# One kept row buffer instead of two: the normalised rows alone in device memory, and sixteen more gathers from the output

### Which function is being tuned?

```python
x = x + conv_scan(ln(x), W0)              # 64 image rows in sequence, each from the row before
t = x + two_of_eight_experts(ln(x))       # per token
x = t + conv_scan(ln(t), W1)              # called x3 below
h = ln(x)                                 # the normalised rows, "hat"
logits = h @ gate_w.T + gate_b            # 32 experts
probs = softmax(logits, axis=tokens)      # over the 8192 tokens of an image
vals, idx = top_k(probs, 8)               # 8 tokens for each of 32 experts and 8 images
pooled = sum_k h[idx] * vals              # rows of h are gathered
y = expert_mlp(pooled)                    # 32 experts, gelu
x[idx] += y * vals                        # scatter-add into the result
```

### What was edited?

The kept buffer holds the normalised rows alone, 64 channels to a token. The two stores of x into it are dropped, and with them the wait for them ahead of `add_x3`. The two stores of hat in 256-byte runs become one store in runs of 512 bytes (two neighbouring tokens). In the tail the 16 gathers fetch hat rows alone, 256 bytes each, and 16 further gathers fetch the x rows from the output; they stand on GpSimd's queue between the first 16 and the `same_before` products. VectorE waits for all of them ahead of its last loop.

```diff
@@ -58,7 +58,6 @@
 PART_AT = [PART_PAIRS[n] * J + K8 * n for n in range(3)]
 PART_END = [PART_PAIRS[n + 1] * J + K8 * n for n in range(3)]
 PART_BATCHES = ({20 + b: (b,) for b in range(B)}, {30 + n: (2 * n, 2 * n + 1) for n in range(B // 2)})
-ROW = 2 * C
 
 
 def build(nc, x, conv0_w, router_w, router_b, expert_w, expert_b, conv1_w, gate_w, gate_b,
@@ -76,8 +75,8 @@
         out_pairs = out.rearrange("b (q h) (j p) c -> q (h j) b (p c)", h=2, p=2)
         out_rows = out.rearrange("b h w c -> (b h w) c")
 
-        kept = nc.dram_tensor("kept_rows", (B, H, W, ROW), F32, kind="Internal").ap()
-        kept_pairs = kept.rearrange("b (q h) (j p) c -> q (h j) b p c", h=2, p=2)
+        kept = nc.dram_tensor("kept_hat", (B, H, W, C), F32, kind="Internal").ap()
+        kept_pairs = kept.rearrange("b (q h) (j p) c -> q (h j) b (p c)", h=2, p=2)
         kept_rows = kept.rearrange("b h w c -> (b h w) c")
 
 
@@ -170,8 +169,8 @@
         w2_sb = pair_tiles[:, 8:12, :].rearrange("p a n -> p (a n)").rearrange("p (e a o) -> p e a o", e=E2, a=2)
         cmp = [tiles.rearrange("p a n -> p (a n)").rearrange("p (g a c) -> p g a c", g=BG, a=NCAND)
                for tiles in (pair_tiles[:, 12:14, :], pair_tiles[:, 14:16, :], hat_tiles[:, 0:2, :])]
-        sel_rows = hat_tiles[:, 2:4, :].rearrange("p a n -> p (a n)").rearrange("p (s c) -> p s c", c=ROW)
-        x_sel, hat_sel, new_rows = sel_rows[:, :, 0:C], sel_rows[:, :, C:ROW], hat3
+        x_sel, hat_sel = [hat_tiles[:, 2 + n, :].rearrange("p (s c) -> p s c", c=C) for n in range(2)]
+        new_rows = hat3
         pooled_t = pair_tiles[0:C + 1, 16, :].rearrange("p (e b) -> p e b", e=E2)
         pooled, moe = [z_half[2][:, n * BG * C:(n + 1) * BG * C].rearrange("p (g c) -> p g c", g=BG) for n in range(2)]
         moe_t = z_half[1][0:C, 0:B * E2].rearrange("p (b e) -> p b e", b=B)
@@ -225,7 +224,6 @@
 
         s_x_loaded = [sem(f"s_x_loaded{n}") for n in range(2)]
         s_stored = [sem(f"s_stored{n}") for n in range(2)]
-        s_kept_x = [sem(f"s_kept_x{n}") for n in range(2)]
         s_kept_hat = sem("s_kept_hat")
         s_sum = [sem(f"s_sum{l}") for l in range(5)]
         s_mean = [sem(f"s_mean{l}") for l in range(5)]
@@ -260,7 +258,7 @@
         s_tv = sem("s_tv")
         s_shift, s_texp = sem("s_shift"), sem("s_texp")
         s_sel, s_pool = sem("s_sel"), sem("s_pool")
-        s_gathered = [sem(f"s_gathered{g}") for g in range(BG)]
+        s_gathered, s_x_gathered = [sem(f"s_gathered{g}") for g in range(BG)], sem("s_x_gathered")
         s_early_ix, s_early_neg, s_early_sum = sem("s_early_ix"), sem("s_early_neg"), sem("s_early_sum")
         s_early_step, s_rescale = sem("s_early_step"), sem("s_rescale")
         s_pool_tr, s_pool_t = sem("s_pool_tr"), sem("s_pool_t")
@@ -357,9 +355,6 @@
                 if runs(q):
                     sp.wait_ge(s_x3, 2 * (q + 1))
                     sp.dma_start(out_pairs[q], x3_t[n][:, :, :]).then_inc(s_stored[n], 16)
-                    for p in range(2):
-                        sp.dma_start(kept_pairs[q][:, :, p, 0:C], x3_t[n][:, :, C * p:C * p + C]
-                                     ).then_inc(s_kept_x[n], 16)
                 q, n = t, par
                 if runs(q) and not (isinstance(q, int) and q == 0):
                     wait(sp, s_x1, 2 * (q - 1))
@@ -367,8 +362,8 @@
                 q = t - L_LOGIT
                 if runs(q):
                     sp.wait_ge(s_hat[3], q + 1)
-                    for p in range(2):
-                        sp.dma_start(kept_pairs[q][:, :, p, C:ROW], hat3[:, p::2, :]).then_inc(s_kept_hat, 16)
+                    sp.dma_start(kept_pairs[q], hat3[:, :, :].rearrange("p (b f) c -> p b (f c)", f=2)
+                                 ).then_inc(s_kept_hat, 16)
 
             all_iterations(iteration)
 
@@ -417,7 +412,7 @@
                 back = 1 if l % 2 else 2
                 wait(gp, tr_sem, per * (q + 1 - back))
                 if l == 3:
-                    wait(gp, s_kept_hat, 32 * q)
+                    wait(gp, s_kept_hat, 16 * q)
                 gp.tensor_tensor(ln_out(l, n), tok(ln_source(l, n)), spread_over(ln_mean[l][:, :], C),
                                  ALU.subtract).then_inc(s_centred[l], 1)
 
@@ -477,14 +472,18 @@
 
             for n in range(2):
                 gp.wait_ge(s_stored[n], 16 * PAIRS // 2)
-                gp.wait_ge(s_kept_x[n], 16 * PAIRS)
-            gp.wait_ge(s_kept_hat, 32 * PAIRS)
+            gp.wait_ge(s_kept_hat, 16 * PAIRS)
             for s in range(SLOTS):
                 gp.wait_ge(s_sel, s // K8 + 1)
                 gp.indirect_dma_start(
-                    out=sel_rows[:, s, :], out_offset=None, in_=kept_rows,
+                    out=hat_sel[:, s, :], out_offset=None, in_=kept_rows,
                     in_offset=bass.IndirectOffsetOnAxis(ap=sel_row[:, s:s + 1], axis=0)
                     ).then_inc(s_gathered[s // K8], 16)
+            for s in range(SLOTS):
+                gp.indirect_dma_start(
+                    out=x_sel[:, s, :], out_offset=None, in_=out_rows,
+                    in_offset=bass.IndirectOffsetOnAxis(ap=sel_row[:, s:s + 1], axis=0)
+                    ).then_inc(s_x_gathered, 16)
 
             for g in range(BG):
                 for k in range(K8):
@@ -843,7 +842,6 @@
                 if not runs(q):
                     return
                 wait(dve, s_stored[n], loads(q, n) - 16)
-                wait(dve, s_kept_x[n], 2 * (loads(q, n) - 16))
                 free_again(dve, s_centred[3], 1, q)
                 for hb in range(2):
                     add_turned(hb, s_carry_tr[1], q, x3_t[n], x2_t[n], s_x3)
@@ -1077,6 +1075,7 @@
                 done(v.tensor_copy(part[1], rest))
                 v.tensor_tensor(part[2], rest, part[1], ALU.subtract).then_inc(s_wt, 1)
 
+            dve.wait_ge(s_x_gathered, 16 * SLOTS)
             for n in range(SLOTS // 2):
                 sl = slice(2 * n, 2 * n + 2)
                 dve.wait_ge(s_total, 2 * n + 2)
```

### Where does the old version spend its time?

One profiled execution on the slowest core, in us unless ns is written; L12 is line 12 of the kernel. 1 busy time (PEld: TensorE's weight loads), 2 busy tenths in 40 slices (PEclk: granted clock), 3 DMA queues, 4 the chain that ended last, 5 costly groups with the idle time before them and its releaser, 6 DMA issues.

```text
span 1472.0 us, 18607 instructions
## 1 busy us (share of the span) xinstructions
PE 1299.4 (88%) x5834; PEld 597.0 (41%) x5834; DVE 1178.3 (80%) x2620; ACT 584.1 (40%) x1118; POOL 686.7 (47%) x673
## 2 busy tenths in 40 slices
PE   2687999999999999999999999999999999885044
PEld 1333344444444444444444444444444444332023
DVE  2467788888888888888889988888888988762984
ACT  1333344444444444444444444444443454422210
POOL 1334454455455555455445545545554454332154
PEclk9899999999999999999999999999999999998557
DMA  1000112222221222222211122222212211114500
GB/s 50 15 18 17 29 43 54 58 58 58 58 58 47 54 58 58 58 58 58 58 46 47 40 56 58 58 58 58 51 50 58 58 44 43 43 45 103 116 24 15
DMA packets 208768, 74.90 MB, mean 51 GB/s; under 512 B 138493, under 2 KB 208189, under 8 KB 208669
## 3 DMA queue, kind: packets, MB, share of 16 engines
q1 hardware_dynamic: 207389, 72.10, 19.8%
q0 software_dynamic: 1024, 1.57, 0.3%
q10 hardware_dynamic: 256, 0.03, 0.0%
HBM read 22.84 MB, written 50.86 MB: 50 GB/s over the span
## 4 chain that ended last, share of the span: by engine, by line
PE 29%; issue 28%; POOL 27%; DVE 12%; ACT 3%; SPq 1%; POOLq 0%; DMA 0%; DVEq 0%; ACTq 0%
PE banks L1142 11%; PE banks L1239 8%; POOL hat_tiles L429 7%; PE banks L1116 4%; POOL hat_tiles L421 4%; POOL hat L421 4%; POOL hat L429 4%; DVE z_half L776 3%; PE banks L1228 3%; POOL gate_part L452 2%; ACT pair_tiles L559 2%; POOL gate_part L458 2%; POOL gate_part L461 1%; POOL ln_mean L413 1%; POOL rl L454 1%
## 5 line engine op out<-in xcount | busy, mean ns | idle before, releaser
L1142 PE MATMUL banks<-pair_tiles,conv_w 128*128 128x512 f32 x1260 | 618.2, 599 | 9.4 <-DVE pair_tiles L763 8.0
L776 DVE TENSOR_TENSOR z_half<-banks,pair_tiles 128x512 f32<-128x512 f32 x512 | 328.1, 683 | 80.4 <-PE banks L1228 80.2
L1142 PEld LDWEIGHTS banks<-pair_tiles,conv_w 128*128 128x128 f32 x1260 | 219.2, 192 | 184.6 <-issue 146.8
L1239 PE MATMUL banks<-z_half,expert_pair_w 128*64 128x512 f32 x1024 | 251.3, 610 | 2.1 <-DVE z_half L776 2.1
L429 POOL TENSOR_TENSOR hat<-hat,ln_rstd 128x1024 f32<-128x1024 f32 x64 | 121.7, 1902 | 213.2 <-DVE ln_rstd L744 213.2
L413 POOL TENSOR_TENSOR ln_mean<-ln_sum,one_over_c 128x16 f32<-128x16 f32 x128 | 28.3, 221 | 341.0 <-DVE ln_sum L723 341.0
L731 DVE TENSOR_REDUCE ln_var<-square 128x16 f32<-128x1024 f32 x128 | 155.2, 1213 | 19.4 <-ACT square L532 19.2
L1228 PE MATMUL banks<-gate_c,spread 128*128 128x512 bf16 x512 | 158.1, 386 | 11.5 <-DVE z_half L776 11.2
L559 ACT ACTIVATE pair_tiles<-banks 64x512 f32<-64x512 f32 x256 | 151.5, 592 | 23.4 <-PE banks L1116 14.8
L429 POOL TENSOR_TENSOR hat_tiles<-hat_tiles,ln_rstd 128x1024 f32<-128x1024 f32 x64 | 121.6, 1901 | 12.1 <-DVE ln_rstd L744 12.1
L537 ACT ACTIVATE ln_dev<-ln_var,eps 128x16 f32<-128x16 f32 x128 | 39.4, 308 | 216.2 <-DVE ln_var L731 215.4
(11 more groups left out here) (186 smaller groups left out, 1516.6 us busy)
## 6 DMA issues: line engine op xcount, KB each, us to landing
pair_tiles<-in_x SPq DMA_DIRECT2D x32, 512.0 KB, 5.1
out_x<-x_t SPq DMA_DIRECT2D x32, 512.0 KB, 3.3
kept_rows<-x_t SPq DMA_DIRECT2D x64, 256.0 KB, 4.8
kept_rows<-hat SPq DMA_DIRECT2D x64, 256.0 KB, 3.5
pair_tiles<-in_L_ffn_weight SPq DMA_DIRECT2D x1, 2080.0 KB
conv_w<-in_L_conv_W SPq DMA_DIRECT2D x4, 80.0 KB, 2.4
bias_rest<-in_L_ffn_expert_b ACTq DMA_DIRECT2D x16, 2.0 KB
conv_w<-in_L_conv_W SPq DMA_DIRECT2D x4, 64.0 KB, 2.5
```

The costliest lines, as they stand in the source:

```text
L776: nc.vector.tensor_tensor(z_half[(2 * k + p) % Z_BUFS][:, :], g_ps[p], halves(dup_c[n][p], k // EPAIRS), ALU.mult).then_inc(s_z, 1)
L1142: last = mm(conv_ps[l][:, :, lo:hi], conv_w[l][:, tap, :], src[:, :, lo + d:hi + d], start=(i == 0), stop=(i == len(SHIFTS) - 1))
L1239: mm(ffn_ps[hb][C * p:C * p + C, :], expert_pair_w[:, a, :], z_half[(2 * k + p) % Z_BUFS][:, :], start=False, stop=(a == EPAIRS - 1), skip ...
```

### How long did it take before?

| | before |
|---|---|
| median of 3 runs | 1474.38 us (1474.27 to 1476.12) |
| profiled execution | 1473.69 us, span 1472.0 us |
| PE busy over the span | 1299.4 us (88%) |
| DVE busy | 1178.3 us (80%) |
| POOL busy | 686.7 us (47%) |
| ACT busy | 584.1 us (40%) |
| DMA traffic | 22.84 MB read, 50.86 MB written in device memory |
| packets | 208768, of them 138493 under 512 bytes |
| store x to output | 32 transfers of 512 KB, 3.3 us to landing |
| store x to the kept rows | 64 transfers of 256 KB, 4.8 us to landing |
| store hat to the kept rows | 64 transfers of 256 KB, 3.5 us to landing |
| gather of kept rows | 16 transfers, 2.5 us to landing |

### What was predicted before the run?

The prediction took the loop to be bound by TensorE and expected nothing there; in the tail minus 2.0 plus 2 to 3 gave about plus 0.4 us, so 1474.8 us, range 1472.6 to 1477.4.

### Faster or slower?

New time over old: 1.0020, so close to no change.

| | before | after |
|---|---|---|
| median of 19 runs each | 1474.93 us (1472.44 to 1476.83) | 1477.72 us (1475.18 to 1479.78) |
| profiled execution, span | 1473.69 us, 1472.0 us | 1475.18 us, 1473.5 us |
| PE / DVE / POOL busy | 1299.4 / 1178.3 / 686.7 us | 1298.3 / 1182.9 / 702.3 us |
| written in device memory | 50.86 MB | 34.08 MB |
| packets, of them under 512 bytes | 208768, 138493 | 109438, 6141 |

The ratio after to before is 1.0020 (95% interval 1.0013 to 1.0027): 2 to 4 us slower, 2.8 us by the medians. A third of the written bytes and nearly half of the packets are gone, and the kernel is slower.

The account below looks back on a forecast made before the run.

Parts of the forecast that it names:

- Fewer and longer stores are worth nothing in the loop: In the TensorE-bound loop, dropping 64 stores and lengthening the others was to gain at most a few tenths of a microsecond.
- Sixteen gathers cost GpSimd 19.8 us, and the products end at about 1441: In the tail, gathers 1.24 us apart run from 1413.8 to about 1433.7, then products need 7.1 us, before TensorE's stage at 1442.14.
- The first weighting of gathered rows falls from 3.17 to 0.68 us: In the tail, with GpSimd's products moved away, VectorE and the MLP were to come up to 2.4 us earlier.
- Two or three of VectorE's later operations are stretched: In the tail, products until 1441 were to run across VectorE's lines 1073 to 1078 and stretch them, plus 2 to 3 us.
- the strongest way to the slower side: VectorE's five operations stand still until the products end and gathers come slower than 1.24 us: 1478 us; slower by over 0.2%: 0.14.
- The sum ends where the weighted rows are ready: In the tail, weighted rows were to be ready at 1442 to 1443 instead of 1442.0, about plus 0.4 us.
- minus 2.0: The sum's term for the tail's gain, from VectorE and the MLP coming earlier once the products moved away.

### Why was the prediction wrong?

The change kept the normalised rows alone in device memory and put sixteen more gathers into the tail. I forecast 1474.8 us (1472.6 to 1477.4), no measurable change; it became 1477.72 against 1474.93 us, a ratio of 1.0020 (1.0013 to 1.0027), just outside the range. About 0.5 us of the distance lie in the base: I added to 1474.38 us, the median of 3 runs of the kernel before, and 19 runs gave 1474.93. The rest is the change itself, plus 2.8 us where I had plus 0.4.

**The main cause.** The sixteen further gathers take GpSimd's time up to the moment when VectorE weights the expert rows, so that GpSimd's sixteen small products fall on VectorE's first operation there. It takes 6.03 us, where it takes 0.69 without them: it stands still until the last product. With the gathers added to the unchanged stores the kernel took 1477.99 us; with all stores changed and no further gathers (the x rows are then missing from the result) 1475.03 us, as before; with the changed kernel's work in an order in which the products end ahead of that operation, 1474.05 us. A second cause adds 1.3 us: GpSimd's closing DRAIN, the instruction that it runs when the scatters have landed and before the kernel ends, took 2.681 us with 32 indirect transfers and 3.987 us with 48.

Point by point:

1. *Fewer and longer stores are worth nothing in the loop, which TensorE bounds.* Right. TensorE is busy for 993.44 us of 1000 where it was 993.04, while DMA's share fell from 0.22 to 0.14; with the stores changed and no further gathers the kernel took 1.0001 times the time of before (0.9992 to 1.0010). The Trainium skill, page "DMA: Bandwidth & Descriptors", section "Specifications", asks for transfers of 512 bytes or more for the full rate. The landing times agree in direction (512 KB in 3.2 us after, 256 KB in 3.5 us before, though with other stores beside them), and the time shows that the rate of these stores bounded nothing.

2. *Sixteen gathers cost GpSimd 19.8 us, and the products end at about 1441.* Right in the end, by two small misses that cancel: the gathers ran from 1412.73 to 1433.2, 20.5 us, as the first two took 1.33 and 1.34 us and not 0.94; the sixteen products took 6.66 us where I had 7.1. They ended at 1439.9, in an execution whose tail began 1.4 us earlier.

3. *The first weighting of gathered rows falls from 3.17 to 0.68 us.* Right, to the digit; the chain came 2.5 us earlier, where my sum had 2.0.

4. *Two or three of VectorE's later operations are stretched, for plus 2 to 3 us.* This is the step that failed. The place was right, the way it works was not, and the term was half of what it measured. I had read the 3.17 us of the kernel before as a stretching. It was a wait: 3.57 us of products before, 6.66 us of products now, and VectorE's operation takes nearly as long as the burst each time. The operation grew by 5.3 us, with the one behind it (0.53 for 0.43 us) by 5.4. The first half of the case that I named as the strongest way to the slower side, VectorE standing still until the products end, is what happened: the first of the five operations was held and the four behind it followed at nearly their usual length. I had given it too little weight. The Trainium skill, page "SBUF — State Buffer", section "Who interferes with whom", says that a VectorE instruction with two SBUF inputs contends with a GpSimd instruction that reads SBUF, and that one with at most one SBUF input, outside the modes in which VectorE uses two ports, doesn't. The traces agree: the products of SBUF data hold a multiplication with two SBUF inputs, while the copy from PSUM at the start of the same burst took 0.29 us as before. By the same section of the Trainium skill whoever starts first keeps the shared ports for the whole instruction; here VectorE waited through some fifteen instructions that followed each other without a gap, and the measurement decides. That these ports are what VectorE waited for is the Trainium skill's account; the runs show the wait and which operations it touches.

5. *The sum ends where the weighted rows are ready, and has no term for what comes behind.* This failed too, as it left a term out. Behind the last scatter the DRAIN grew by 1.31 us (2.681 to 3.987), which no row of the page shows.

The sum as predicted: minus 2.0, plus 2 to 3, about plus 0.4 us. As the profiles have it, from the last write of logits, where the loop ends: minus 2.5 (first operation), minus 1.5 (expert MLP), plus 5.4 (the held operation and its neighbour), plus 0.2 (last stage and scatters), plus 1.3 (DRAIN), together plus 2.9; the medians say plus 2.8.

The minus 1.5 us of the MLP stands in no step of the prediction. One of its stages of 128 matmuls ran at another clock. Its timeline rows and the window over it (us, busy us and count of PE, PEld, DVE, ACT, POOL; granted clock; DMA share; GB/s), in the kernel before, in the changed one, and with the stores changed and no further gathers:

```profile
1432.30 3.64 PE L1363 MATMUL banks<-pair_tiles,logits 128*32 128x64 f32 x128 [0.69 <-ACT logits L670]
1432.30:1435.94 3.64, 3.64 (x128) 3.39 (x128) 0.00 (x0) 0.00 (x0) 0.00 (x0) 0.50 0.02 5
...
1428.44 2.03 PE L1362 MATMUL banks<-pair_tiles,logits 128*32 128x64 f32 x128 [0.69 <-ACT logits L669]
1428.44:1430.47 2.03, 2.03 (x128) 1.87 (x128) 0.00 (x0) 0.00 (x0) 1.66 (x2) 1.00 0.18 40
...
1433.20 1.99 PE L1356 MATMUL banks<-pair_tiles,logits 128*32 128x64 f32 x128 [0.69 <-ACT logits L664]
1433.20:1435.19 1.99, 1.99 (x128) 1.83 (x128) 0.00 (x0) 0.00 (x0) 0.00 (x0) 1.00 0.03 8
```

The granted clock over the stage was 0.50 (1.2 GHz) in the kernel before and 1.00 (2.4 GHz) in the other two. The third kernel has the tail of before up to this stage, so within one and the same tail the step up can come ahead of the stage or behind it. Does it belong to the change, then? The lengths of the tails, laid beside the medians, say something on it:

| kernel | this stage, us | tail in the profile, us | against before | median against before |
|---|---|---|---|---|
| before | 3.64 | 110.3 | | |
| stores changed, no further gathers | 1.99 | 109.1 | -1.3 | -0.1 |
| changed | 2.03 | 113.2 | +2.9 | +2.8 |
| old stores, sixteen further gathers | 2.04 | 113.6 | +3.3 | +2.9 |
| changed, products ahead of six gathers | 1.99 | 109.2 | -1.2 | -1.0 |
| changed, eight further gathers | 1.99 | 106.9 | -3.5 | -3.7 |

Each kernel with further gathers agrees with the medians within 0.4 us when the slow stage of before is its base. The kernel without them stands apart by 1.2 us, nearly what the stage is worth. That fits if most executions without further gathers have the stage at the lower clock and most with them, where it comes 2.5 us earlier, at the higher one; the minus 1.5 us would then be a second gain of the change. It is an inference: the executions that give the medians have no time for this stage.

### What carries over to other kernels?

When work is added on an engine off the critical path, don't only ask whether it still ends in time; ask what the instructions behind it will now run beside. If they form a gapless burst on GpSimd and the neighbour is a VectorE operation with two SBUF inputs, count the whole rest of the burst as a wait, and move the burst beside operations that read PSUM or beside idle time: here that was worth 3.7 us with no work taken away. And where TensorE stands between its two clocks, a stage that moves by 2.5 us may change its length as well; here that is inferred and not shown. Last, count the price of a GpSimd indirect transfer twice: 1.25 us where it is issued and 0.08 us at the end of the program.

### What did the runs show of the hardware that was not expected?

- A burst of overlapping GpSimd instructions (one every 0.39 us, 0.42 us long) keeps VectorE's operation out until its last instruction; that last one then takes 0.865 us. This was so with 16 products (VectorE's 0.69 us became 6.03 and 6.08 us) and with 8 (0.68 became 3.17 and 3.20 us). Where no such operation waited, the sixteenth product took 0.42 us.
- Issuing gathers doesn't hold that operation: beside them it took 0.68 us in four kernels. Two gathers at that place took 1.30 to 1.34 us in all four, where 0.94 is usual. Why stays open: with six gathers behind the products, a gather beside a VectorE operation of the same kind took 0.94 us.
- A gather of 128 rows costs GpSimd 1.25 us from start to start, with rows of 512 bytes and of 256 bytes alike.
- GpSimd's closing DRAIN grows with the indirect transfers issued in the whole program, 2.681, 3.334 and 3.987 us for 32, 40 and 48: 0.082 us each.
